# Diffusion attention and routed experts: attention values normalised between VectorE's block transposes instead of TensorE's transposes

**Profile.** How to read it: one execution, slowest core, us unless ns; L and a number is a source line. 1 busy time by engine, 2 the same in 40 slices (tenths; PEclk the granted TensorE clock), 3 DMA queues, 4 the chain that set the end, 5 groups by cost and what they waited for, 6 DMA issues and landing times. The chain is left out here.

```text
span 1116.4 us, 17406 instructions
## 1 busy us (share of the span) xinstructions
PE 1032.4 (92%) x5756; PEld 702.8 (63%) x5756; DVE 671.4 (60%) x1902; ACT 721.1 (65%) x1106; POOL 384.5 (34%) x353
## 2 busy tenths in 40 slices
PE   5899999999999999998899996999999999989966
PEld 3234545555455455544588875888888888878842
DVE  5225265454735645354785777677677776679927
ACT  2797767667776766666655662676677766768804
POOL 5121030513323141224426243444433443254315
PEclk9899999999999999999999987999999999989989
DMA  7673816427082542832433133334443344446456
GB/s 267 133 246 61 264 31 204 122 84 256 18 261 73 174 150 69 275 148 91 147 100 115 62 135 123 124 133 148 147 161 119 138 143 142 151 143 224 149 215 256
DMA packets 48960, 167.47 MB, mean 150 GB/s; under 512 B 10160, under 2 KB 16688, under 8 KB 42864
## 3 DMA queue, kind: packets, MB, share of 16 engines
q1 hardware_dynamic: 38170, 136.94, 36.9%
q0 software_dynamic: 10560, 29.14, 8.2%
q10 hardware_dynamic: 150, 0.41, 0.2%
HBM read 102.74 MB, written 63.70 MB: 149 GB/s over the span
## 5 line engine op out<-in xcount | busy, mean ns | idle before, releaser
L589 ACT ACTIVATE E<-PS,VV 128x1024 f32<-128x1024 f32 x256 | 271.6, 1119 | 73.7 <-PE PS L974 72.6
L1737 PE MATMUL PH<-XP,W1P 128*128 128x512 f32 (+1 forms) x1104 | 233.1, 369 | 4.9 <-DVE HP L1678 4.5
L1737 PEld LDWEIGHTS PH<-XP,W1P 128*128 128x128 f32 x1104 | 185.8, 192 | 44.5 <-DVE HP L1678 8.1
L974 PE MATMUL PS<-OPB,OPA 102*128 102x512 bf16 x512 | 137.9, 386 | 11.4 <-DMA OPB<-norm_parts 5.7
L1678 DVE TENSOR_TENSOR HP<-PH,HP 128x512 fp32r<-128x512 f32 x156 | 106.7, 686 | 64.8 <-ACT HP L1584 64.3
L957 PE MATMUL PO<-E,VA 128*32 128x512 f32 x1024 | 143.5, 610 | 0.0
L1579 ACT ACTIVATE PH<-PH,B 128x512 f32<-128x512 f32 (+1 forms) x184 | 107.5, 596 | 53.9 <-PE PH L1737 44.9
L1502 POOL DMA_INDIRECT choice_rows<-Y,DI x78 | 79.3, 1016 | 182.3 <-DVE Y L1635 160.8
L974 PEld LDWEIGHTS PS<-OPB,OPA 102*128 102x128 bf16 x512 | 37.7, 98 | 155.4 <-ACT E L589 68.7
L1570 ACT CAST W2P<-WG 128x512 fp32r<-128x512 f32 x92 | 56.9, 621 | 103.6 <-PE PB L1768 63.6
L462 POOL DMA_INDIRECT expert_rows<-PAY,SLOT x64 | 62.7, 979 | 157.5 <-issue 80.1
(11 more groups left out here) (254 smaller groups left out, 1611.2 us busy)
## 6 DMA issues: line engine op xcount, KB each, us to landing
expert_rows<-ZERO SPq DMA_DIRECT2D x8, 4160.0 KB, 12.8
WG<-experts SPq DMA_DIRECT2D x23, 1152.0 KB, 5.1
WG<-experts SPq DMA_DIRECT2D x23, 1028.0 KB, 5.2
OPB<-q_parts SPq DMA_DIRECT2D x192, 64.0 KB
YC<-choice_rows SPq DMA_DIRECT2D x8, 1024.0 KB, 13.0
q_parts<-QP SPq DMA_DIRECT2D x48, 128.0 KB
OPA<-q_parts SPq DMA_DIRECT2D x31, 192.0 KB
X<-x SPq DMA_DIRECT2D x8, 512.0 KB, 11.1
```

The costliest lines, as they stand in the source:

```text
L589: a.activation(E[:, s % 2, h, :, :], PS[:, u % 2, :, :], ACT.Exp, scale=vec("tau_t")[:, 4 * (s // 2) + h:4 * (s // 2) + h + 1]).then_inc(e ...
L974: ins = t.matmul(PS[:, u % 2, jc, :], OPA[0:KA, m, key:key + P], OPB[0:KA, m, hh * N:hh * N + N], start=True, stop=True)
L1737: last = m.matmul(PH[:, u % BANKS, at:at + w], W1P[:, a, k * HID + c * P:k * HID + c * P + P], XP[:, o, k, 0:w], start=(k == 0 and (a, o) ...
```

**Old kernel.**

| | before |
|---|---|
| time, median of 3 runs | 1119.54 us (1118.16 to 1120.02) |
| time of the profiled execution | 1118.23 us |
| its span in the trace | 1116.4 us |
| TensorE matmul busy | 1032.4 us (92%) |
| TensorE weight load busy | 702.8 us (63%) |
| ScalarE busy | 721.1 us (65%) |
| VectorE busy | 671.4 us (60%) |
| GpSimd busy | 384.5 us (34%) |

**Computes.**

```python
# x is (8, 512, 256); H = 16 heads of 16, eight experts, two per token
def token_diffusion(x, Wqk, Wv, Wo, tau):            # per batch, on a layer-normed x
    qk, v = heads(x @ Wqk), heads(x @ Wv)
    dot = einsum('bhnd,bhmd->bhnm', qk, qk)
    q2 = sum(qk * qk, -1)
    attn = softmax((2 * dot - q2[..., None] - q2[..., None, :]) / 4 * tau)
    out = einsum('bhnm,bhmd->bhnd', attn, v)         # values, then heads side by side
    return out.transpose(0, 2, 1, 3).reshape(b, n, d) @ Wo
x = x + token_diffusion(layernorm(x), ...) * gamma1
x = x + channel_diffusion(layernorm(x), ...) * gamma2
...
h = gelu(einsum('te,ieh->tih', xf, w1) + b1)         # top 2 of 8 experts
out = sum((einsum('tih,ihe->tie', h, w2) + b2) * weights[..., None], 1)
```

**Patch.** Before, TensorE turned `OT` (values by tokens) into rows of tokens in `PB`, VectorE divided by the softmax's sums into `ON`, TensorE turned the result back, and ScalarE copied it into `OTN`, the projection's operand. After, VectorE does it all: it transposes 32x32 blocks of two `OT` groups into `TK`, takes the reciprocals, multiplies into `TN`, and transposes the blocks of that into `OTN`. The rows of `OTN` come in another order of heads, so the rows of the projection's weights are loaded in that order, by eight DMAs of 16 rows. `untok0` and `untok1` move one position earlier in the bodies, `ontok` falls away, and the projection stays at position 5 (slot 7 in the tail). The later uses of `PB` are numbered anew (only the numbers change there; left out below).

```diff
-PRE_USES, POST_USES, LATE_USES = 7, 18, 4
+PRE_USES, POST_USES, LATE_USES = 7, 12, 4
...
-POST_AT = {2: ['residual', 'untok0'], 3: ['untok1'], 4: ['ontok'], 5: ['proj'], 6: ['z2'], 8: ['x2t'], 9: ['qkc'], 10: ['gram'],
+POST_AT = {1: ['untok0'], 2: ['residual', 'untok1'], 5: ['proj'], 6: ['z2'], 8: ['x2t'], 9: ['qkc'], 10: ['gram'],
...
-           5: [('chan_stats', B - 2), ('ontok', B - 1)], 7: [('proj', B - 1)], 8: [('chan_norm', B - 2)], 9: [('z2', B - 1)],
+           5: [('chan_stats', B - 2)], 7: [('proj', B - 1)], 8: [('chan_norm', B - 2)], 9: [('z2', B - 1)],
...
-        REC = sb("REC", [P, C, H], f32)
+        REC = sb("REC", [P, 2, N // 32], f32)
...
+        TK, TN = Z3T, ON[:, :, :].rearrange("p (m c) e -> p m (c e)", m=KC)
...
             sp.dma_start(KT[:, :], consts).then_inc(v_loaded, 16)
             wview = weights.rearrange("p (w k n) -> p w k n", w=6, k=KC)
             sp.dma_start(WA[:, :, :, :], wview[:, 0:2]).then_inc(w_loaded, 16)
-            sp.dma_start(WB[:, :, :, :], wview[:, 2:6]).then_inc(w_rest, 16)
+            sp.dma_start(WB[:, 1:4, :, :], wview[:, 3:6]).then_inc(w_rest, 16)
+            for h in range(H // KC):
+                q, g = h % 4, h // 4
+                at = 32 * q + DH * g
+                sp.dma_start(WB[at:at + DH, 0, :, :], wview[DH * h:DH * h + DH, 2]).then_inc(w_rest, 16)
             for b in range(1, B):
                 sp.dma_start(X[:, C * b:C * b + C, :], xv[b]).then_inc(x_rest, 16)
             sp.wait_ge(setup_pool, 6)
...
-            def ontok(b, par):
-                for m in range(KC):
-                    a.copy(OTN[:, m, :], takep(b, 4 + m)).then_inc(post_free[m], 1)
-            do["ontok"] = ontok
-
...
             def evacuate(b, g):
                 act.wait_ge(pv_done, SETS * b + 2 * g + 2)
                 if g == 0:
-                    at_least(act, post_full, POST_USES * (b - 1) + C)
+                    at_least(act, otn_ready, KC * b)
                 a.copy(OT[:, g, :], PO[:, :]).then_inc(po_read, 1)
 
             def att_end(b, par, pos, first):
...
-                dve.wait_ge(w_rest, 16)
+                dve.wait_ge(w_rest, 16 * (1 + H // KC))
...
             do["np"] = parts
 
 
-            def untok(half):
+            def untok(m):
                 def step(b, par):
 
-                    if half == 0:
+                    if m == 0:
                         post.at(b)
-                    for c in (2 * half, 2 * half + 1):
-                        ps = takep(b, c).rearrange("p (h e) -> p h e", e=32)
-                        post.did(v.reciprocal(REC[:, c, :], ps[:, :, DH]))
-                        post.wait()
-                        v.tensor_tensor(ON[:, c, :].rearrange("p (h e) -> p h e", e=DH), ps[:, :, 0:DH],
-                                        REC[:, c, :].unsqueeze(2).to_broadcast([P, H, DH]), ALU.mult).then_inc(post_free[c % 2], 1)
+                    dve.wait_ge(po_read, GROUPS * b + 2 * m + 2)
+                    for r in range(2):
+                        post.did(v.transpose(TK[:, r, :], OT[:, 2 * m + r, :]))
+                    post.wait()
+                    blocks = TK[:, :, :].rearrange("p r (j e) -> p r j e", e=32)
+                    post.did(v.reciprocal(REC[:, :, :], blocks[:, :, :, DH]))
+                    post.wait()
+                    for r in range(2):
+                        post.did(v.tensor_tensor(TN[:, m, :].rearrange("p (j r d) -> p r j d", r=2, d=DH)[:, r], blocks[:, r, :, 0:DH],
+                                                 REC[:, r, :].unsqueeze(2).to_broadcast([P, N // 32, DH]), ALU.mult))
+                    post.wait()
+                    v.transpose(OTN[:, m, :], TN[:, m, :]).then_inc(otn_ready, 1)
                 return step
             do["untok0"], do["untok1"] = untok(0), untok(1)
 
...
                 return step
             do["v0"], do["v1"] = vv(0), vv(1)
-            def untok(half):
-                def step(b, par):
-                    pe.wait_ge(po_read, GROUPS * (b + 1))
-                    for c in (2 * half, 2 * half + 1):
-                        ps = givep(b, c)
-                        for g in range(GROUPS):
-                            i = t.transpose(ps[:, g * P:g * P + P], OT[:, g, c * P:c * P + P], ident)
-                        i.then_inc(post_full, 1)
-                return step
-            do["untok0"], do["untok1"] = untok(0), untok(1)
-
-            def ontok(b, par):
-                emptied(pe, b, 2)
-                emptied(pe, b, 3)
-                for m in range(KC):
-                    ps = givep(b, 4 + m)
-                    for c in range(C):
-                        i = t.transpose(ps[:, c * P:c * P + P], ON[:, c, m * P:m * P + P], ident)
-                    i.then_inc(post_full, 1)
-            do["ontok"] = ontok
-
             def rows_times(b, j, lhs, rhs):
                 for i in range(2):
...
             def proj(b, par):
                 if isinstance(b, int) and b == 0:
                     pe.wait_ge(setup_done, 1)
-                emptied(pe, b, 4)
-                emptied(pe, b, 5)
-                rows_times(b, 6, OTN, lambda k: mat(wo, k))
+                pe.wait_ge(otn_ready, KC * (b + 1))
+                rows_times(b, 0, OTN, lambda k: mat(wo, k))
             do["proj"] = proj
             def x2t(b, par):
...
```

More of the change, by code:

```diff
@@ L306, in program @@
         w_rest = sem("w_rest")
-        post = Chain(None, post_links, STATS + C + 9)
+        post = Chain(None, post_links, STATS + 2 * 5 + 9)
         ends = Chain(None, end_links, 2 * STATS + C)
@@ L545, in scalar_program @@
             do["v0"], do["v1"] = vv(0), vv(1)
-            def ontok(b, par):
-                for m in range(KC):
-                    a.copy(OTN[:, m, :], takep(b, 4 + m)).then_inc(post_free[m], 1)
-            do["ontok"] = ontok
             def x2t(b, par):
                 for k in range(KC):
-                    affine(X2T[:, k, :], takep(b, 8 + k), vec("ln2_w")[:, k:k + 1], vec("ln2_b")[:, k:k + 1]
+                    affine(X2T[:, k, :], takep(b, 2 + k), vec("ln2_w")[:, k:k + 1], vec("ln2_b")[:, k:k + 1]
                            ).then_inc(post_free[k], 1)
@@ L559, in qkc @@
                 for i in range(2):
-                    a.copy(QC[:, 2 * i:2 * i + 2, :], takep(b, 10 + i).rearrange("p (c e) -> p c e", c=2)
+                    a.copy(QC[:, 2 * i:2 * i + 2, :], takep(b, 4 + i).rearrange("p (c e) -> p c e", c=2)
                            ).then_inc(post_free[i], 1)
@@ L564, in mixc @@
             def mixc(b, par):
-                a.copy(MB[:, :, :], takep(b, 14).rearrange("p (k e) -> p k e", k=2)).then_inc(post_free[0], 1)
+                a.copy(MB[:, :, :], takep(b, 8).rearrange("p (k e) -> p k e", k=2)).then_inc(post_free[0], 1)
             do["mix"] = mixc
             def weff(b, par):
-                a.copy(WE[:, :, :], takep(b, 15).rearrange("p (k e) -> p k e", k=2)).then_inc(post_free[1], 1)
+                a.copy(WE[:, :, :], takep(b, 9).rearrange("p (k e) -> p k e", k=2)).then_inc(post_free[1], 1)
             do["weff"] = weff
@@ L755, in proj @@
                 for i in range(2):
-                    v.tensor_tensor(X1[:, 2 * i:2 * i + 2, :], takep(b, 6 + i).rearrange("p (c e) -> p c e", c=2),
+                    v.tensor_tensor(X1[:, 2 * i:2 * i + 2, :], takep(b, i).rearrange("p (c e) -> p c e", c=2),
                                     X1[:, 2 * i:2 * i + 2, :], ALU.add).then_inc(post_free[i], 1)
-                emptied(dve, b, 6)
-                emptied(dve, b, 7)
+                emptied(dve, b, 0)
+                emptied(dve, b, 1)
                 post_stats(lambda c: X1[:, c, :])
@@ L770, in gram @@
             def gram(b, par):
-                v.tensor_copy(GS[:, :, :], takep(b, 12)[:, 0:2 * P].rearrange("p (k e) -> p k e", k=2)).then_inc(post_free[0], 1)
-                emptied(dve, b, 12)
+                v.tensor_copy(GS[:, :, :], takep(b, 6)[:, 0:2 * P].rearrange("p (k e) -> p k e", k=2)).then_inc(post_free[0], 1)
+                emptied(dve, b, 6)
                 v.tensor_tensor(DG[:, :, :], GS[:, :, :], const("ident").unsqueeze(1).to_broadcast([P, 2, P]),
@@ L777, in dist @@
             def dist(b, par):
-                ps = takep(b, 13)[:, 0:2 * P].rearrange("p (k e) -> p k e", k=2)
+                ps = takep(b, 7)[:, 0:2 * P].rearrange("p (k e) -> p k e", k=2)
                 for q in range(4):
@@ L785, in dist @@
                 i.then_inc(post_free[1], 1)
-                emptied(dve, b, 13)
+                emptied(dve, b, 7)
                 post.wait()
@@ L812, in chan @@
                 for i in range(2):
-                    v.tensor_tensor(X1[:, 2 * i:2 * i + 2, :], takep(b, 16 + i).rearrange("p (c e) -> p c e", c=2),
+                    v.tensor_tensor(X1[:, 2 * i:2 * i + 2, :], takep(b, 10 + i).rearrange("p (c e) -> p c e", c=2),
                                     X1[:, 2 * i:2 * i + 2, :], ALU.add).then_inc(post_free[i], 1)
-                emptied(dve, b, 16)
```

(31 more changed lines are left out.)

**Effect.** Run time stayed within half a per cent, down by 0.4%.

The kernel after the change took 1115.95 us (median of 20 runs, 1111.85 to 1121.63), the kernel before beside it 1120.35 us (1114.93 to 1126.33, 20 runs). The ratio is 0.996, with a 95% interval of 0.9945 to 0.9976: faster by 4.4 us, where 22 were forecast. The profiled execution took 1112.5 us, its span is 1110.7 us.

A forecast was written before the change was run, and what follows sets the result against it. The prediction took TensorE to bound the attention stage: eight batches at 3.0 us give 24 us, less 2 us charged for the last batch and weight loads, net gain 22 us. It forecast 1097.5 us, range 1088 to 1110.

The forecast's parts named there:

- the four multiplications per batch "at 0.42 us": Multiplications of attention values by the reciprocals on VectorE, priced at 0.42 us each.
- The other prices: VectorE's six block transposes of 128x512 per batch, at 0.69 us each like the two-input 128x512 operation.
- the strongest way to a slower kernel: Block transposes of some 2.5 us hold VectorE, projection waits about 5 us per batch, near 1135 us; chance of slower 0.08.
- TensorE sets the pace, and its 24 transposes per batch lie on the path: Attention stage: three groups of eight transposes leave the pacing engine, 3.4 us per batch including 0.60 us of waiting.
- the forecast of 3.0 us a batch: Attention batches: 3.4 us off TensorE less 0.4 us at position 4; eight batches give 24 us.
- the 0.6 us of waiting for ScalarE's copy: TensorE's wait before the first transpose group, 0.60 us per batch, counted as saved.
- waiting for the exponentials: Position 4: ScalarE's two exponentials of 1.12 us each set its length; 0.4 us taken off the gain.
- The moved work "well inside VectorE's idle time": Attention on VectorE: about 6.5 us per batch where 2.7 us stood, claimed to fit its idle time.
- 2 us for the tail and the weight loads: Charge of 2 us in all: last batch sharing VectorE with the experts, eight weight loads before the first exponential.

**Why the prediction was right in its direction and wrong in its size.**

**The main cause.** The change won 4.4 us instead of the forecast 22 mainly because the new multiplications on VectorE stood still while GpSimd computed the residual of the same batch (the normalised rows that the projection is added to, in two operations of 1.9 us). They read both tensor inputs from SBUF, the old ones one from PSUM. The 32 multiplications took 28.5 us, up to 2.12 us each; with the block transposes written to PSUM and nothing else changed they took 12.1 us, all near 0.42, and the kernel 1105.24 instead of 1115.95 us (0.9871 of the kernel before, interval 0.9837 to 0.9905, against 0.996, 0.9945 to 0.9976). That is 10 of the 17.6 us that were missing. In the traces, where the two kernels lie 9.1 us apart, about 3.0 of these were lost in the bodies, 2.2 before the `PAY` transposes of the last body and 4.0 in the first slots of the tail.

The Trainium skill has this in "SBUF — State Buffer", section "Who interferes with whom": a VectorE instruction with two SBUF inputs contends with a GpSimd instruction that reads SBUF, and whichever comes second waits for the other to finish. The traces agree: the multiplications ended 0.28 us after a GpSimd operation ended, and with one input in PSUM they kept 0.42 us beside the same operations.

**The step that failed: the four multiplications per batch "at 0.42 us".** They took 0.93 us on average. The price came from a row whose input was the PSUM tile `PB`; the diff had just put `Z3T`, an SBUF tile, in its place. The row's shape was right, its memory wasn't. The other prices held: the block transposes, estimated at 0.69 us from a two-input operation of the same size, took 0.69 and 0.71 us, and the strongest way to a slower kernel, transposes of 2.5 us, did not come about.

**TensorE sets the pace, and its 24 transposes per batch lie on the path: right.** In the steady bodies the forecast of 3.0 us a batch was nearly the gain of the kernel without the collision: 66.30 us before, 63.43 with the transposes in PSUM, 2.9 us less. Its terms come out too: per body TensorE's busy time fell by 2.6 us (2.8 forecast), the 0.6 us of waiting for ScalarE's copy fell away, and 0.25 us of waiting for the exponentials came in (0.4 forecast). With the collision a body took 64.11, 2.2 us less than before, mainly since VectorE was late for what TensorE needs next: at one step TensorE waited 1.30 instead of 0.86 us for a copy of the norms.

**The moved work "well inside VectorE's idle time": wrong at the end of attention.** Idle time in a 60 us stretch says nothing of the moment. In the last body VectorE does both halves of the attention values before it normalises `PAY`, the rows of another batch that go to the experts, and TensorE stood 9.8 us for that. VectorE sets the pace there (8.60 of 10 us busy, TensorE 0.65), so transposes taken off TensorE win nothing: from the channel addition to the `PAY` transposes it took 15.4 us before, 20.3 after and 18.1 with the transposes in PSUM, and the lead over the kernel before fell from 14.7 to 9.8 us. In the first slots of the tail VectorE had the halves ahead of the experts' subtractions into `HP`, TensorE waited up to 3.76 us, its granted clock was 0.69 in the stretch of the last projection, and the projection took 6.01 us, against 3.72 with the transposes in PSUM and a clock of 1.00; the lead fell from 9.5 to 5.4. The sum had charged 2 us for the tail and the weight loads, and nothing for the last body. Without the collision these two places lost 2.6 and 0.2 us (17.6 to 15.0, 14.5 to 14.3).

**What stays open.** With the collision gone, about 14 of the 22 us are there. The rest lies, by the trace, in the same two places, where the forecast had put a gain of 3.0 us each: the lead reached 17.6 us before them, about six times 2.9, and fell to 14.3. TensorE still waits 7.6 us before the `PAY` transposes of the last body. That another order would bring it back isn't shown: with the last body reordered as well, so that only the first half stands before that normalisation, the kernel took 1104.91 us, with the tail spread out on top 1108.53. In the first of these the wait was 6.4 us, of which a collision of the normalisation itself with the residual made 1.6, and 1.1 us won by the last value matmuls were gone behind a wait of 3.1 us for a gather of the experts' rows.

**The experts don't eat the lead.** What attention had won when TensorE came out of the tail's first slots (5.4 us with the change, 14.3 with PSUM) was there at the end of the span (5.7 and 14.8).

**What to carry to other kernels.**

When work moves to another engine, take the price of an operation from a row whose operands lie in the same memories, and look which engine runs at that very moment on the same memory: here an operation of 0.42 us became one of up to 2.1. An idle PSUM bank for an intermediate that VectorE reads beside GpSimd was worth 10 us. And a share of idle time doesn't pay for moved work in the stages at the end, where another engine waits for the mover's next result: follow its order there.

**What the runs showed of the hardware.**

- 32x32 block transposes of 128x512 float32 on VectorE took 0.69 us from SBUF to SBUF and 0.70 us into PSUM, and did not slow beside GpSimd's residual.
- The subtraction and scaling of 128x256 float32 with per-partition scalars, four in 1.38 us alone, took 3.02 us beside the residual, though only one input is a tensor. The Trainium skill, in "SBUF — State Buffer", section "Who interferes with whom", says that this operation can take the shared ports too when its operands meet certain conditions; no run here tells the conditions apart.
- Casts of 128x512 from float32 to bfloat16 took 0.43 us, and up to 1.15 us; with the transposes in PSUM such a cast ended 0.28 us after a GpSimd multiplication that ran beside it.
- TensorE's granted clock was 0.69 in an 11 us stretch that began in a wait of 3.76 us, and 1.00 in the corresponding stretch where the wait was 2.07 us.
